# The per-token scaling of the feed-forward activations moved from POOL to VectorE

**Profiler page.** How to read it: one execution, slowest core, us unless ns; L and a number is a source line. 1 busy time by engine, 2 the same in 40 slices (tenths; PEclk the granted TensorE clock), 3 DMA queues, 4 the chain that set the end, 5 groups by cost and what they waited for, 6 DMA issues and landing times.

```text
span 3323.6 us, 47794 instructions; the slowest of 8 cores (3301.4 to 3323.6 us)
## 1 busy us (share of the span) xinstructions
PE 2825.8 (85%) x15788; PEld 1487.8 (45%) x15788; DVE 1872.0 (56%) x3273; ACT 1460.5 (44%) x2089; POOL 562.6 (17%) x618
## 2 busy tenths in 40 slices
PE   3999999997799898989898884527999999999997
PEld 1455555553344343434343432214655555555553
DVE  3445888853432524334342525238888788878872
ACT  3663333331421423233332323124666776767665
POOL 0111222210000000000000000001233343434335
PEclk9999999998899999999998996759999999999999
DMA  8772444411401222223241304960021111112101
GB/s 208 242 232 84 149 165 159 146 39 59 150 26 45 42 50 40 58 32 64 27 72 42 52 13 54 135 71 9 9 68 34 35 42 60 35 35 64 38 27 51
DMA packets 139460, 246.01 MB, mean 74 GB/s; under 512 B 62032, under 2 KB 88656, under 8 KB 137168
## 3 DMA queue, kind: packets, MB, share of 16 engines
q1 hardware_dynamic: 131664, 217.77, 27.2%
q0 software_dynamic: 7552, 25.18, 1.9%
HBM read 175.79 MB, written 67.13 MB: 73 GB/s over the span
## 4 chain that ended last, share of the span: by engine, by line
PE 63%; DVE 14%; ACT 7%; issue 7%; DMA 5%; SPq 3%; POOL 1%; DVEq 1%; ACTq 0%; POOLq 0%
PE pr L644 13%; PE ph L695 10%; PE pk L563 10%; PE pv L563 10%; PE po L666 6%; PE po2a L714 5%; PE po2b L714 5%; DMA xqt<-xqs 2%; DVE mx L1304 1%; DVE ph L1260 1%; PE pkv L612 1%; DVE cmx L1311 1%; ACT ot L850 1%; DVE xr L1160 1%; ACT ot L857 1%
## 5 line engine op out<-in xcount | busy, mean ns | idle before, releaser
L695 PE MATMUL ph<-xqT,w1q_s 128*128 128x258 bf16 x4096 | 552.8, 278 | 61.6 <-DVE Y L1269 39.7
L695 PEld LDWEIGHTS ph<-xqT,w1q_s 128*128 128x128 fp8e4 x4096 | 396.4, 99 | 251.4 <-issue 120.9
L926 ACT ACTIVATE ph<-hb,cbcol,w1col 128x256 f32<-128x256 f32 x512 | 290.1, 567 | 364.7 <-DVE hb L1255 364.2
L294 POOL TENSOR_TENSOR st<-st,cst 128x1 f32<-128x1 f32 x96 | 80.6, 839 | 1749.3 <-DVE st L288 1736.6
L714 PE MATMUL po2a<-w2q_s,hq 128*128 128x512 fp8e4 x1024 | 309.0, 384 | 0.8 <-ACT hq L959 0.8
L714 PE MATMUL po2b<-w2q_s,hq 128*128 128x512 fp8e4 x1024 | 309.5, 384 | 0.0
L529 POOL TENSOR_TENSOR Y<-Y,sc2B 128x512 f32<-128x512 f32 x256 | 287.9, 1157 | 77.4 <-ACT sc2B L979 77.2
L1269 DVE SCALAR_TENSOR_TENSOR Y<-hb,w2col,ph 128x256 f32<-128x256 f32 x512 | 246.8, 482 | 72.2 <-DVE ph L1260 42.9
L1255 DVE TENSOR_TENSOR hb<-ph,invB 128x258 f32<-128x258 f32 x512 | 216.2, 422 | 108.4 <-PE ph L695 105.4
L1147 DVE TENSOR_TENSOR ot<-po,boB 128x512 f32<-128x512 f32 x64 | 42.7, 688 | 394.4 <-PE po L666 392.7
L1260 DVE SCALAR_TENSOR_TENSOR ph<-hb,w0col,ph 128x256 f32<-128x256 f32 x512 | 245.4, 479 | 17.9 <-ACT ph L926 17.7
(11 more groups left out here) (195 smaller groups left out, 4668.8 us busy)
## 6 DMA issues: line engine op xcount, KB each, us to landing
qstage<-w1t SPq DMA_DIRECT2D x16, 2048.0 KB, 10.7
qstage<-w2t SPq DMA_DIRECT2D x16, 2048.0 KB, 10.7
xin<-x SPq DMA_DIRECT2D x32, 512.0 KB, 11.5
xr<-x SPq DMA_DIRECT2D x32, 512.0 KB, 6.3
x<-xr SPq DMA_DIRECT2D x32, 512.0 KB, 10.4
x2in<-x SPq DMA_DIRECT2D x16, 1024.0 KB, 4.9
out<-x2in SPq DMA_DIRECT2D x32, 512.0 KB, 6.1
xqT<-xqt SPq DMA_DIRECT2D x16, 516.0 KB, 4.9
```

Of the source, the lines that this page charges most:

```text
L695: mm = t.matmul(out=ph[g % 3][:, 0:258], lhsT=w1q[:, c, s * 128:(s + 1) * 128], rhs=xqT[:, k % 2, c, :], start=(c == 0), stop=(c == 7))
L926: a.activation(out=ph[g % 3][:, 0:256], in_=hb[:, g % 4, 1:257], func=AF.Identity, bias=cbcol[:, s:s + 1], scale=wcol[1][:, s:s + 1]).then ...
```

**Starting point.**

- median of 3 runs: 3321.18 us (3320.03 to 3327.8)
- profiled execution: 3325.16 us
- its span, slowest core: 3323.6 us
- PE (TensorE) busy: 2825.8 us, 85%
- DVE (VectorE) busy: 1872.0 us, 56%
- ACT (ScalarE) busy: 1460.5 us, 44%
- POOL busy: 562.6 us, 17%

**Task.**

```python
def act_quant(x):
    scale = 127.0 / jnp.clip(jnp.max(jnp.abs(x), axis=-1, keepdims=True), 1e-05)
    return jnp.clip(jnp.round(x * scale), -128, 127) / scale
...
h = bit_linear(x, w1)                    # 1024 -> 4096, ternary weights
h = depthwise_conv1d(h, conv_w, conv_b)  # three taps along the tokens
h = jax.nn.silu(h)
return bit_linear(h, w2)                 # act_quant(h), then 4096 -> 1024
...
x = x + _layernorm(attention(_layernorm(x)))
x = x + _layernorm(_L0_ffn_ref(_layernorm(x), w1, conv_w, conv_b, w2))
```

**Modification.** The multiplication of one pair of `Y` (128 x 512, in place) by `sc2B` leaves POOL's program and enters VectorE's, in the same loop step `p`, behind the running maximum. The new place waits for the factors at each pair instead of once a chunk, and for VectorE's own last recorded result. ScalarE still waits on `s_ml`.

```diff
@@ gpsimd_program
-                q = p - (LP - 3)
-                if 0 <= q < NP:
-                    m = q // 16
-                    if q % 16 == 0:
-                        g.wait_ge(s_sc, m + 1)
-                    g.tensor_tensor(out=Y[:, q % RP, :, :], in0=Y[:, q % RP, :, :],
-                                    in1=sc2B[:, m % 2, :, None].broadcast_to([128, 256, 2]),
-                                    op=OP.mult).then_inc(s_ml, 1)
@@ vector_program
                         v.tensor_reduce(out=cmx[:, :], in_=mx[:, :, :, :].rearrange("p a t b -> p t a b"),
                                         axis=AX.XY, op=OP.max).then_inc(s_cm, 1)
+                q = p - (LP - 3)
+                if 0 <= q < NP:
+                    v.wait_ge(s_sc, q // 16 + 1)
+                    own.wait()
+                    v.tensor_tensor(out=Y[:, q % RP, :, :], in0=Y[:, q % RP, :, :],
+                                    in1=sc2B[:, (q // 16) % 2, :, None].broadcast_to([128, 256, 2]),
+                                    op=OP.mult).then_inc(s_ml, 1)
```

**Forecast.** TensorE and VectorE were both taken as near the limit; VectorE's 3.28 + 0.61 + 0.36 = 4.25 us a pair against 4.05. Expecting 0.23 us a pair, or 54 us, it predicted 3375 us, 3345 to 3415 with 8 chances in 10.

**Effect.** Slower: a run takes 3.2% more time than it did.

| | before | after |
|---|---|---|
| median | 3320.61 us | 3428.16 us |
| ratio, 95% interval | | 1.0318 (1.0298 to 1.0338) |
| span of the profiled core | 3323.6 us | 3424.9 us |
| VectorE busy in 2500 to 2700 us | 162.20 us | 172.63 us |
| TensorE busy in 2500 to 2700 us | 184.95 us | 170.77 us |

The kernel became 3.2% slower, some 107 us.

What follows compares the result with a forecast made beforehand.

Steps and rivals of the forecast that it cites:

- POOL's operation lay on no path: POOL's scaling ahead of the narrowing to hq: its 1157 ns operation is on no path, so giving it up buys nothing.
- longer bursts: VectorE's running maximum, 1213 ns every second pair: TensorE with three banks stops behind a longer burst; 0.61 us more if nothing filled.
- its own bounds of 47 us (all idle time filled) and 143 us (none filled): Whole kernel: the increase over 234 steps lies between 47 and 143 us, expected near the lower end, 54 us.
- The cost of one product: VectorE's added 128x512 product: about 0.61 us once a pair, from 1225 ns for 128x1024.
- That POOL itself mostly waits for the factors: POOL's idle time before the change: claimed to be mostly waiting for the factors; no size given.
- What can be filled: VectorE's idle time ahead of the eviction to hb: 0.39 us a pair is waiting for TensorE and can be filled.
- the forecast's 0.40 us over two pairs: VectorE's stream in the steady stretch: 4.25 us a pair against 4.05, 0.20 us more for each pair.
- The count: Steps with both a first product and a scaling: 234 of 256, used to scale the increase per pair.
- The rival named: VectorE's idle time before eviction and taps takes the product, TensorE keeps pace: about 3322 us; within 0.3% had chance 0.07.

**Why the prediction was right about the direction and wrong about the size.**

The prediction said 3375 us, at most 3415; measured were 3428 us. Slower was right, and so was the reason: POOL's operation lay on no path, and VectorE pays for what it takes over. It foresaw, too, that TensorE with only three banks would stop behind longer bursts, but gave this no term and took the low end of its own bounds of 47 us (all idle time filled) and 143 us (none filled).

The main cause of the 107 us is that VectorE's stream grew by more than its idle time could take in. Over two pairs 1.39 us were added and 0.50 us of idle time was filled, so two pairs take 7.93 us in place of 7.06, and VectorE now sets the pace. It is the half of the products in every second step, behind the running maximum and ahead of the tap that frees the next bank for TensorE, that is paid for in full. With only these 128 of the 256 products made (the others left out) the kernel took 3406 to 3410 us, a ratio of 1.0294, against 1.0318 of the whole change. With only the other 128 made it took 3310 to 3314 us, a ratio of 1.0003. But moving the products away from the maxima does not save the change, as the idle time there holds only 0.50 us. With all 256 made and all but one in each chunk placed in the steps without a maximum, the kernel still took 3393 to 3404 us, a ratio of 1.0234.

Step by step:

- The cost of one product, estimated at 0.61 us from an operation of twice the size: 0.60 us from its start to the next operation's. Right.
- That POOL itself mostly waits for the factors was a misreading: its longest idle time, 359.9 us from 2300 to 3200 us, was for VectorE's result behind the final maximum, against 70.5 us for the factors. Nothing in the sum rests on it.
- What can be filled. The prediction took all idle time ahead of the eviction, 0.39 us a pair or 0.78 over two pairs, for fillable. This is the step that failed: 0.50 us over two pairs was filled. A part of the idle time is one long wait in a chunk, 2.4 us before, which stayed (3.0 us after) while the short ones went. The prediction also treated the idle time as if it could be filled from any step. It lies in the steps without a maximum and took up only the product there: the product in the other step, 0.79 us, was paid in full, that of the step without a maximum cost 0.60 less 0.50. Together 0.89 us over two pairs, measured 0.88. With both products made this is the same sum as 1.39 less 0.50, so the place adds nothing to the miss here. It shows where less work is added: with a product of one token in place of 256, hardly 0.2 us of work, the kernel still took 3364.6 us and VectorE still waited the same 0.35 us for TensorE.
- TensorE had no slack. In the kernel before it began the product into the bank in question 0.14 us after VectorE's tap had freed it (2721.67 to 2721.81 us), as soon as where it visibly waits for that tap (0.15 us).
- The wait for the running maximum was missing in the sum: 0.19 us in every second step. With it the sum closes, from the forecast's 0.40 us over two pairs: 0.40 + 0.28 (0.78 less 0.50) + 0.19 = 0.87 us. Taking this wait away alone, by asking for it ahead of the maximum, shortened two pairs by 0.19 us as reckoned, but the kernel only by some 5 us. TensorE's granted clock averaged 0.95 there against 0.97. It fell behind the final maximum in ten of 12 chunks, and these were about 1 us longer than the two in which it stayed full.
- The meeting with POOL's residual sum was not seen: once a chunk a product takes about 0.6 us longer.
- TensorE's clock was not in the sum. In the kernel before it fell to its lower level 8 times in 13 chunks, in the kernel after 13 times in 12, in every one of them at the change of the second product's chunk. There the two pairs took 9.8 to 10.1 us before at full clock, 11.5 us in the one chunk in which it fell, and 11.4 to 11.5 us after. At some 1.6 us for each fall, half a fall more in a chunk is an estimated 0.8 us, some 11 of the 107 us. No run tried it alone.
- The count: 234 of 256 steps hold both, 14.6 chunks. A chunk grew from 65.0 to 71.8 us, 6.8 x 14.6 = 99 us. The other 8 us lie outside the stretch read and were not followed.

The rival named, that the product fills idle time and TensorE keeps the pace, is true for one half of the products: those in the steps without a maximum.

**What to carry to other kernels.**

Idle time of an engine is an average over steps that differ. Before work is put into it, look in the order of time at which step the idle time is in, and whether the new work stands ahead of or behind the operation that frees the buffer another engine waits for: here 128 operations of one kind cost 2.9% in one step and nothing in the next. A wait for an engine's own last result costs what had overlapped until then, 0.19 us behind a 1.21 us reduction. Where two engines are both near the limit, a loop through few buffers can bind before either is full: with the 128 products behind the maxima alone, VectorE waited 0.35 us and TensorE 0.67 us within the same two pairs.

**What the runs showed of the hardware.**

VectorE's product of two SBUF operands waits for POOL's sum of two SBUF operands. In the kernel after, in order of time:

```profile
2704.10 2.35 POOL L545 TENSOR_TENSOR x2in<-x2in,ff 128x1024 f32<-128x1024 f32 x1
2704.39 1.21 DVE L1296 TENSOR_REDUCE mx<-Y 128x256 f32<-128x1024 f32 x1
2705.70 1.30 DVE L1309 TENSOR_TENSOR Y<-Y,sc2B 128x512 f32<-128x512 f32 x1
```

The product takes 1.30 us in place of 0.68 and ends at 2707.00, 0.55 us behind POOL's end at 2706.45; the reduction with one SBUF operand keeps its 1.21 us beside the same POOL instruction. It is so at all 12 meetings from 2300 to 3210 us (1.30 or 1.31 us, once 1.60). A product of one token has a median of 0.155 us and took 0.76 to 1.06 us at its 12 meetings, ending 0.01 to 0.03 us behind POOL's sum each time, so it did not share but waited. The Trainium skill, "SBUF — State Buffer", in "SBUF: two separate sides", describes a port pair that POOL and VectorE instructions with two SBUF inputs hold exclusively for a whole instruction; this trace agrees with it.
